# Value rows in whole 128-partition runs, one weight moved to an earlier block, one load queue, and a new order of steps

**Trace summary.** How to read it: one execution, slowest core, us unless ns; L and a number is a source line. 1 busy time by engine, 2 the same in 40 slices (tenths; PEclk the granted TensorE clock), 3 DMA queues, 4 the chain that set the end, 5 groups by cost and what they waited for, 6 DMA issues and landing times.

```text
span 107.0 us, 1879 instructions; the slowest of 8 cores (102.5 to 107.0 us)
## 1 busy us (share of the span) xinstructions
PE 90.4 (84%) x634; PEld 73.0 (68%) x634; DVE 55.5 (52%) x207; ACT 38.2 (36%) x102; POOL 12.1 (11%) x31
## 2 busy tenths in 40 slices
PE   6963999998990399849999988899996989999991
PEld 6951694455780298739979963339983978899980
DVE  0320126999551061387757274748155688946411
ACT  3020202757931000335443210576810348355210
POOL 6020002000000020020020132000002200064300
PEclk9995569999999755997699999999999999999999
DMA  2989999999999999998100000000000000000001
GB/s 43 236 265 294 287 299 307 195 227 232 159 234 250 408 402 301 279 256 252 54 0 0 6 3 0 0 0 0 6 3 0 0 0 0 6 0 0 0 0 49
DMA packets 5142, 13.52 MB, mean 126 GB/s; under 512 B 442, under 2 KB 2746, under 8 KB 4878
## 3 DMA queue, kind: packets, MB, share of 16 engines
q1 hardware_dynamic: 4846, 12.50, 42.7%
q10 hardware_dynamic: 288, 0.92, 3.7%
HBM read 13.28 MB, written 0.13 MB: 125 GB/s over the span
## 4 chain that ended last, share of the span: by engine, by line
PE 46%; DMA 17%; SPq 16%; DVE 13%; issue 4%; POOL 2%; ACT 0%; DVEq 0%
DMA third_w<-in_third_w 17%; PE ps L505 13%; PE ps L527 9%; PE ps L494 9%; SPq L401 6%; PE ps L477 5%; SPq L398 5%; PE ps L463 4%; SPq L392 4%; PE ps L469 3%; PE ps L656 2%; POOL rstd L439 2%; DVE hu L993 2%; DVE stats L782 1%; DVE sg L991 1%
## 5 line engine op out<-in xcount | busy, mean ns | idle before, releaser
L505 PE MATMUL ps<-xnT,up 128*128 128x112 f32 (+2 forms) x136 | 23.8, 325 | 0.1
L505 PEld LDWEIGHTS ps<-xnT,up 128*128 128x128 f32 (+1 forms) x136 | 21.3, 203 | 0.6 <-issue 0.2
L494 PE MATMUL ps<-rows,pT 125*64 125x128 f32 x192 | 14.4, 313 | 0.0
L494 PEld LDWEIGHTS ps<-rows,pT 125*64 125x64 f32 x192 | 12.7, 160 | 0.8 <-issue 0.2
L993 DVE SCALAR_TENSOR_TENSOR hu<-sg,ps 128x112 f32<-128x112 f32 (+2 forms) x34 | 10.1, 314 | 4.6 <-ACT sg L732 4.3
L477 PE MATMUL ps<-cols,qk 128*64 128x500 f32 x48 | 11.4, 595 | 0.8 <-DVE qk L1025 0.8
L527 PE MATMUL ps<-hu,down 128*128 128x112 f32 (+2 forms) x64 | 11.3, 318 | 0.2 <-DVE hu L993 0.2
L732 ACT ACTIVATE sg<-ps 128x224 f32<-128x224 f32 (+2 forms) x25 | 7.6, 316 | 10.1 <-PE ps L505 9.2
L527 PEld LDWEIGHTS ps<-hu,down 128*128 128x128 f32 (+1 forms) x64 | 9.8, 191 | 0.4 <-DVE hu L993 0.4
L439 POOL TENSOR_TENSOR rstd<-var,minus_half 128x1 f32<-128x1 f32 (+1 forms) x7 | 4.0, 571 | 51.2 <-DVE var L787 51.2
L681 ACT COPY xnT<-ps 128x128 f32<-128x128 f32 (+1 forms) x7 | 2.0, 280 | 21.2 <-PE ps L463 21.0
(11 more groups left out here) (138 smaller groups left out, 113.9 us busy)
## 6 DMA issues: line engine op xcount, KB each, us to landing
cols<-in_ctxT SPq DMA_DIRECT2D x6, 500.0 KB, 12.5
rows<-in_ctx SPq DMA_DIRECT2D x6, 448.0 KB, 17.3
up<-in_up SPq DMA_DIRECT2D x1, 1760.0 KB, 26.0
up<-in_up SPq DMA_DIRECT2D x1, 1280.0 KB, 20.2
down<-in_down SPq DMA_DIRECT2D x1, 896.0 KB, 27.1
second_w<-in_second_w ACTq DMA_DIRECT2D x1, 770.0 KB, 8.5
down<-in_down SPq DMA_DIRECT2D x1, 640.0 KB, 21.0
spread<-in_spread SPq DMA_DIRECT2D x1, 336.0 KB, 26.2
```

The lines of the kernel that those rows point to most:

```text
L494: mm = pe.matmul(bank[HALF * half:HALF * half + HALF, :], pT[0:BR, s, j, HALF * half:HALF * half + HALF], rows[0:BR, s, half, j, :], start ...
L505: mm = pe.matmul(ring(name)[0:M, part * n:part * n + n], up[layer][:, part, t * 128:t * 128 + M], xs, start=True, stop=True)
```

**Timings so far.**

| | before |
|---|---|
| time, median of three | 107.84 us (107.44 to 108.61) |
| span of the profiled execution, slowest core | 107.0 us (cores 102.5 to 107.0) |
| TensorE matmuls busy | 90.4 us (84%) |
| VectorE, ScalarE, GpSimd busy | 55.5, 38.2, 12.1 us |
| loaded from HBM | 13.28 MB, in the first half of the span |

**Reference program.**

```python
x = x + _L0_xattn_ref(_layernorm(x), ctx_1024, ...)   # both-way cross attention, gated
x = x + _L0_ffn_ref(_layernorm(x), ...)               # 8 experts, top 2, 2 shared
x = x + _L1_xattn_ref(ctx_1024, ctx_1024, _layernorm(x), wi, mask)
x = x + _L1_ffn_ref(_layernorm(x), ...)               # 8 experts, top 2, gated shared expert

# in _L0_xattn_ref
char2sub = softmax((char @ Wq_c.T + bq_c) @ (sub @ Wk_s.T + bk_s).T * scale) @ (sub @ Wv_s.T + bv_s)
sub2char = softmax((sub @ Wq_s.T + bq_s) @ (char @ Wk_c.T + bk_c).T * scale) @ (char @ Wv_c.T + bv_c)
sub2char = _interp_linear(sub2char, 56)
gate = sigmoid(concat(char2sub, sub2char) @ Wg.T + bg)
return gate * char2sub + (1 - gate) * sub2char
```

**Change tried.** The rows of a sample are loaded by one transfer of 128 partitions, a whole run of 6 KB for each (the last three partitions take rows that nothing reads), instead of three transfers of 2 KB pieces for each pair and one for its last 13 partitions. Only the last sample, which ends the tensor, is split in 112 and 13. A `sum` step waits for both samples of its pair. `WvsT` moves from the third weight block to the second, and `c2s` waits for the second. The second block's load moves from ScalarE's queue to SyncE's, behind two chunks of columns. The loads and the steps are reordered; the number of steps of each kind stays. In the new list the first scores come before `qs`, two of the four warming steps come much later, and `fuse:0` comes first.

```diff
@@ -55,8 +55,8 @@
 
 FIRST = dict(Wqc=D, Wks=D, ident=D, bq_c=1, bk_c=1, bq_s=1, bk_s=1)
 SECOND = dict(WqsT=D, WkcT=D, Wvc=D, Wvs=D, WgaT=D, WgbT=D, bv_s_cols=D, bv_c_cols=D, bv_c_row=D, bg_row=D,
-              bv_s_row=D, w_interp=2 * PAIRS, WvcT=D)
-THIRD = dict(WvsT=D, wi=D, wiT=D, router=2 * E + 1, gate_bias=E, least_lead=E * E)
+              bv_s_row=D, w_interp=2 * PAIRS, WvsT=D, WvcT=D)
+THIRD = dict(wi=D, wiT=D, router=2 * E + 1, gate_bias=E, least_lead=E * E)
 
 
 RING = 6
@@ -78,29 +78,30 @@
 
 
 STEPS = """
-    warm:4 warm:1 warm:3 warm:2 stats:0 norm:0 fuse:0 xnT:0 qs kc qk fuse:1 s2 s2exp rows score:0,0,1 max:0,0,1
-    score:0,0,0 max:0,0,0 penalty score:0,0,2 max:0,0,2 top:0,0 vc s2mix exp:0,0,0 score:0,1,1 max:0,1,1 exp:0,0,2
-    score:0,1,2 turn:0,0,2 max:0,1,2 turn:0,0,0 p2 exp:0,0,1 score:0,1,0 turn:0,0,1 sum:0,0,0 sum:0,0,1 max:0,1,0
-    top:0,1 exp:0,1,2 exp:0,1,1 exp:0,1,0 turn:0,1,1 any sum:0,0,2 anyrow turn:0,1,0 avg:0,0 turn:0,1,2 on:0,0 s2c
-    gate:0 c2s:0 mix:0 sum:0,1,0 sum:0,1,1 sum:0,1,2 stats:1,0 norm:1,0 xnT:1,0 avg:0,1 on:0,1 gate:1 c2s:1
...
+    fuse:0 xnT:0 warm:4 stats:0 norm:0 qk max:0,0,0 score:0,0,1 kc max:0,0,1 max:0,0,2 score:0,0,0 qs
+    score:0,0,2 top:0,0 warm:2 exp:0,0,2 s2 s2exp s2mix rows max:0,1,1 fuse:1 turn:0,0,2 score:0,1,1 vc
+    max:0,1,0 exp:0,0,0 score:0,1,0 score:0,1,2 exp:0,0,1 p2 turn:0,0,0 turn:0,0,1 sum:0,0,0 max:0,1,2 exp:0,1,0
+    sum:0,0,1 exp:0,1,2 exp:0,1,1 top:0,1 sum:0,0,2 any anyrow turn:0,1,0 turn:0,1,1 avg:0,0 turn:0,1,2 s2c
+    on:0,0 c2s:0 gate:0 mix:0 sum:0,1,0 sum:0,1,1 stats:1,0 avg:0,1 sum:0,1,2 norm:1,0 on:0,1 xnT:1,0 gate:1
+    c2s:1 mix:1 stats:1,1 hu:0,5,0 norm:1,1 tile:0,5,0 hu:0,1,0 tile:0,1,0 tile:0,0,0 warm:3 hu:0,0,0 tile:0,8,0
+    hu:0,8,0 warm:1 xnT:1,1 lg:0 softmax:0 rank:0 hu:0,8,1 tile:0,8,1 tile:0,0,1 gates:0 hu:0,0,1 tile:0,4
+    tile:0,7 tile:0,3 hu:0,4 hu:0,7 tile:0,2 gt:0 hu:0,3 tile:0,6 hu:0,2 innerd:0,4 hu:0,6 tile:0,9,0 tile:0,1,1
+    inner:0,1,0 down:0,4 hu:0,9,0 down:0,8,0 down:0,9,0 hu:0,1,1 innerd:0,5,0 inner:0,6 innerd:0,2,0 innerd:0,3
+    down:0,1,0 y:0,0 innerd:0,0 down:0,5,0 down:0,2,0 innerd:0,7 down:0,3 down:0,6 down:0,0 down:0,7,0
...
 """
 
 
@@ -324,8 +325,8 @@
         x_loaded = sem("x_loaded")
         sel_loaded = sem("sel_loaded")
         cols_loaded = [[sem(f"cols_loaded{s}{c}") for c in range(3)] for s in range(PAIRS)]
-        rows_loaded = [[sem(f"rows_loaded{s}{c}") for c in range(3)] for s in range(PAIRS)]
-        rest_loaded = [sem(f"rest_loaded{s}") for s in range(PAIRS)]
+        rows_loaded = [[sem(f"rows_loaded{s}{h}") for h in range(2)] for s in range(PAIRS)]
+        rest_loaded = sem("rest_loaded")
         stored = sem("stored")
 
         zeroed = sem("zeroed")
@@ -381,7 +382,7 @@
 
             return tile.rearrange("p (n q) -> p n q", q=HALF)[:, :, 0:S]
 
-        rows_dram = d["ctx"].rearrange("(p h) (r j) e -> p r h (j e)", h=2, j=BLOCKS)
+        rows_dram = d["ctx"].rearrange("s (r j) e -> (s r) (j e)", j=BLOCKS)
         cols_dram = d["ctxT"].rearrange("(p h) e n -> p e h n", h=2)
 
         block = ctx.enter_context(nc.Block())
@@ -392,29 +393,40 @@
                 sp.dma_start(cols[:, s].rearrange("p h j r -> p h (j r)")[:, :, c * CHUNK:(c + 1) * CHUNK],
                              cols_dram[s][:, :, c * CHUNK:(c + 1) * CHUNK]).then_inc(cols_loaded[s][c], 16)
 
-            def load_rows(s):
-
-                dst = rows[:, s].rearrange("p h j e -> p h (j e)")
-                sp.dma_start(dst[MAIN:BR], rows_dram[s][MAIN:BR]).then_inc(rest_loaded[s], 16)
-                for c in range(3):
-                    some = slice(4 * D * c, 4 * D * (c + 1))
-                    sp.dma_start(dst[0:MAIN, :, some], rows_dram[s][0:MAIN, :, some]).then_inc(rows_loaded[s][c], 16)
+            def load_rows(s, h):
+
+
+                first = (2 * s + h) * BR
+                n = 128 if first + 128 <= SAMPLES * BR else MAIN
+                sp.dma_start(rows[0:n, s, h].rearrange("p j e -> p (j e)"),
+                             rows_dram[first:first + n]).then_inc(rows_loaded[s][h], 16)
+
+            def load_rest():
+                sp.dma_start(rows[MAIN:BR, PAIRS - 1, 1].rearrange("p j e -> p (j e)"),
+                             rows_dram[SAMPLES * BR - BR + MAIN:SAMPLES * BR]).then_inc(rest_loaded, 16)
+
 
             sp.dma_start(first_w[:, :], d["first_w"]).then_inc(first_in, 16)
+            load_cols(0, 0)
+            load_cols(0, 1)
+            sp.dma_start(second_w[:, 0:n_second], d["second_w"]).then_inc(second_in, 16)
+            load_cols(0, 2)
             sp.dma_start(selT[:, :], d["selT"]).then_inc(sel_loaded, 16)
-            for c in range(3):
-                load_cols(0, c)
+            load_rest()
+            load_cols(1, 0)
+            load_cols(1, 1)
+            load_cols(1, 2)
+            load_rows(0, 0)
+            load_rows(0, 1)
             sp.dma_start(mask_u8[:, :], d["mask"]).then_inc(mask_in, 16)
-            for c in range(3):
-                load_cols(1, c)
-            load_rows(0)
-            load_rows(1)
+            load_rows(1, 0)
+            load_rows(1, 1)
+            sp.dma_start(up[0][:, :, :], d["up0"]).then_inc(up_in[0], 16)
             sp.dma_start(third_w[:, :], d["third_w"]).then_inc(third_in, 16)
-            sp.dma_start(up[0][:, :, :], d["up0"]).then_inc(up_in[0], 16)
             sp.dma_start(spread0[:, :, :], d["spread0"]).then_inc(spread_in[0], 16)
+            sp.dma_start(spread1[:, :, :], d["spread1"]).then_inc(spread_in[1], 16)
             sp.dma_start(down[0][:, :, :], d["down0"]).then_inc(down_in[0], 16)
             sp.dma_start(up[1][:, :, :], d["up1"]).then_inc(up_in[1], 16)
-            sp.dma_start(spread1[:, :, :], d["spread1"]).then_inc(spread_in[1], 16)
             sp.dma_start(down[1][:, :, :], d["down1"]).then_inc(down_in[1], 16)
 
             for s in range(PAIRS):
@@ -481,9 +493,10 @@
 
             def chunk_of_sum(layer, s, c):
                 if layer == 0:
-                    if c == 0:
-                        pe.wait_ge(rest_loaded[s], 16)
-                    pe.wait_ge(rows_loaded[s][c], 16)
+                    for h in range(2):
+                        pe.wait_ge(rows_loaded[s][h], 16)
+                    if s == PAIRS - 1:
+                        pe.wait_ge(rest_loaded, 16)
                 if layer == 1 and c == 0:
 
                     pe.wait_ge(y_read[s], 1)
@@ -627,13 +640,14 @@
                               ).then_inc(ring_filled, 1)
                 elif kind == "c2s":
                     s, = at
-                    pe.wait_ge(third_in, 16)
+                    pe.wait_ge(second_in, 16)
                     await_ring(pe, name, copied=[f"on0,{s}"])
                     products_of(name, [(0, D, onT[:, columns(span(s))], W["WvsT"])]).then_inc(ring_filled, 1)
                 elif kind == "lg":
 
                     layer, *pair = at
                     n, sl = E + layer, span(*pair)
+                    pe.wait_ge(third_in, 16)
                     await_ring(pe, name, copied=[f"xnT{2 * layer + 1},{s}" for s in pairs_in(sl)])
                     products_of(name, [(s * n, n, xnT[:, columns(span(s))], W["router"][:, layer * E:layer * E + n])
                                        for s in pairs_in(sl)]).then_inc(ring_filled, 1)
@@ -674,7 +688,6 @@
         @block.scalar
         def _(act):
             act.dma_start(x_in[:, :, :], d["x"]).then_inc(x_loaded, 16)
-            act.dma_start(second_w[:, 0:n_second], d["second_w"]).then_inc(second_in, 16)
 
             def copy(name, out):
                 act.wait_ge(ring_filled, filled(name))
@@ -934,6 +947,7 @@
                     score = lg[:, sl, 0:E]
                     sums = lsum[:, sl, 0:1 + layer]
                     dve.wait_ge(lg_exp, due("lg", *at))
+                    dve.wait_ge(third_in, 16)
                     if layer:
                         dve.tensor_scalar(lsum[:, sl, 1:2], lg[:, sl, E:E + 1], 1.0, None, ALU.add)
                     step(dve.tensor_reduce(lsum[:, sl, 0:1], score, X, ALU.add))
```

More of the change, by code:

```diff
@@ L86 @@
[L86 to L100, removed]
@@ L101 @@
-    innerd:1,10 hu:1,8 innerd:1,13 down:1,3 down:1,5 tile:1,12 hu:1,12 innerd:1,8 inner:1,12,1 inner:1,12,0
-    innerd:1,2 down:1,6 down:1,0 down:1,7 down:1,10 down:1,2 down:1,8 down:1,13 down:1,1 down:1,9,0 down:1,12,0
-    y:1,0 down:1,12,1 down:1,9,1 y:1,1 yT:1,0 yT:1,1
+    fuse:0 xnT:0 warm:4 stats:0 norm:0 qk max:0,0,0 score:0,0,1 kc max:0,0,1 max:0,0,2 score:0,0,0 qs
+    score:0,0,2 top:0,0 warm:2 exp:0,0,2 s2 s2exp s2mix rows max:0,1,1 fuse:1 turn:0,0,2 score:0,1,1 vc
+    max:0,1,0 exp:0,0,0 score:0,1,0 score:0,1,2 exp:0,0,1 p2 turn:0,0,0 turn:0,0,1 sum:0,0,0 max:0,1,2 exp:0,1,0
@@ new lines @@
+    inner:0,1,0 down:0,4 hu:0,9,0 down:0,8,0 down:0,9,0 hu:0,1,1 innerd:0,5,0 inner:0,6 innerd:0,2,0 innerd:0,3
+    down:0,1,0 y:0,0 innerd:0,0 down:0,5,0 down:0,2,0 innerd:0,7 down:0,3 down:0,6 down:0,0 down:0,7,0
```

(14 more changed lines are left out.)

**Predicted.** The prediction took TensorE, busy 84% of the span, to bound the kernel, with data limiting after the change. Its sum: 107.8 - 4.5 - 2.5 - 1.5 + 0.3 - 0.5 = 99.3 us, range 96 to 103 us.

**Effect.** New time over old: 0.926, so faster.

The changed kernel takes 100.25 us (median of 4 runs, 99.56 to 100.32), beside 108.22 us for the kernel before on the same chip. The ratio is 0.926, with a 95% interval of 0.919 to 0.933. The prediction was 99.3 us, in a range of 96 to 103. Stages are therefore compared by the medians of the eight cores in the profiled executions.

What follows compares the result with a forecast made beforehand.

Steps and rivals of the forecast that it cites:

- The wait for the weight goes: First block's value product: its 4.46 us wait for the third weight block goes once the weight is in the second block.
- The second pair's sums regain the clock, 2.5 us: Second pair's weighted sums, 48 matmuls in 5.39 us at reduced clock: should keep the high clock, saving another 2.5 us.
- The rows load at 300 GB/s: Value-row loads, 20 to 32 us: whole 6 KB runs on 128 partitions go at about 300 GB/s instead of about 200.
- they land by 30 us: All value rows in by 30 us, first up-projection block by 34; the chain wants them at about 30 and 35.
- the 0.3 us taken back for late loads: Loads of rows and first up-projection block: data then limits, so 0.3 us was added back to the time.
- The start gains 1.5 us: Kernel start: first scores no longer stand behind the 2.61 us wait for the second block; counted as 1.5 us.
- The later reordering gives 0.5 us: Later order of steps: its reordering was given a gain of 0.5 us.

**Why the total came out right, and where two steps were wrong.**

**The main cause.** The time fell from 108.2 to 100.25 us first of all because the value rows load at about 300 GB/s instead of about 200. They had held up all that stood behind them in the queue: the value weight (TensorE idled 4.46 us for it on the slowest core), the second pair's rows and the first up-projection block. With the row loads changed alone, the weight, the queue and the order of steps being as before, the first expert tile started 3.7 us earlier (median of eight cores, 42.0 to 38.3) and the kernel took 0.959 of its time, against 0.926 with the whole change. The second cause is the order behind the first expert tile, together with two warming steps (matmuls whose result nothing uses) in a 1.1 us gap. With rows and weight changed and the old order kept, the stretch from the first tile to the end took 62.2 us (median); with the new order from there on it took 59.5. These two make up the median core's 7.3 us (104.6 to 97.3): 4.3 before the first expert tile and 3.0 behind it.

**The wait for the weight goes: right, for a reason only half given.** The prediction took off 4.46 us because the weight moves to an earlier block. The wait went. But the weight moved alone left TensorE waiting for rows (0.47 and 0.86 us on one core) and for the up-projection block (0.35 us), and brought the first tile forward by about 1.5 us. The row loads alone cut the wait to 0.84 us at most. The 4.46 us are also those of the slowest core alone: over the eight cores of the kernel before the wait was 0.15 to 4.46 us, 2.4 in the median.

**The second pair's sums regain the clock, 2.5 us: right.** They took 5.39 us before and 2.84 after on the slowest core, 2.55 us less. It is no gain on every core: four of the eight cores of the kernel before already took 2.84 us there, and four took 4.51 to 5.39. It shows in the time because the slowest core is what is timed.

**The rows load at 300 GB/s: right; they land by 30 us: 1.7 us late, at no cost.** Measured were 281 to 309 GB/s, the rows in at 31.7 us and the up-projection block at 35.1, against 30 and 34 forecast. The chain wanted them later than forecast too, at 34.40 and 39.00 us instead of about 30 and 35, since the start had gained nothing. So the 0.3 us taken back for late loads was not lost: TensorE waits for neither. The Trainium skill, "DMA: Bandwidth & Descriptors", section "Why a DMA increments its semaphore by 16 and not by 1", says that a load from these queues uses the largest number of DMA engines, up to 16, that divides the outermost size of both its source and its destination; by that rule the 13-partition loads used 13 engines and those of 112 and 128 partitions all 16. The trace shows the 16 engines busy either way (DMA share 1.02 to 1.07 before and 0.98 to 1.01 after, from 20 to 32 us), so idle engines aren't what sets 200 and 300 GB/s apart. Whether it was the 2 KB pieces, the 112 partitions or the additional small loads was not tried and stays open.

**The start gains 1.5 us: wrong.** The first scores do begin earlier, by 5.4 us on the slowest core (16.67 to 11.27) and 3.9 in the median. But the first value sum starts 2.0 us later on the slowest core (25.89 to 27.90) and 0.3 later in the median. The step that failed was to count an earlier first score as an earlier sum. All scores of both pairs, the keys and the queries stand before that sum in either order, two warming steps now stand in the same stretch (1.49 and 0.94 us), and until about 18 us the work runs at half the clock: four score matmuls took 1.93 us there and 1.06 behind it. That an early first score is no early sum shows in the kernel before too: the core with the earliest first score, at 12.84 us, then stood 3.3 us for columns and began its sums at 27.87, while the slowest core began at 16.67 and 25.89. Nor would a faster TensorE have helped much: the interpolated context rows, which the queries need, land at 15.2 us on the new queue (3.1 + 12.1), and their product starts at 16.15. With the two late warming steps moved to the very start, the first scores began at 11.4 us and the first sum at 27.2 (medians of eight cores), against 11.2 and 26.6 without that.

**The later reordering gives 0.5 us: wrong, it gave 3.0.** The step that failed is the term of 0.5 us itself, for which the prediction gave no reason: it counted neither the work that the new order packs closer nor the clock that the old order lost. Two sizes can be told apart. Where the clock stayed full, the stretch behind the first tile took 61.4 us in the old order (with the row loads changed alone) and 59.5 in the new: 1.9 us by order. With the weight moved alone, and with weight and rows, such cores took 61.0 to 61.2 and 61.6 us, so this size is 1.5 to 2.1 us. About 0.9 of it lies before the second layer's first score (19.6 and 18.7 us after the first tile) and 0.9 in the last feed-forward layer. The rest, 1.2 us, is clock. In the old order TensorE idled 1.1 us for the second pair's normalised x, just before its transpose and router product. On all eight cores of the kernel before the granted clock then fell from full speed (2.4 GHz) to half (1.2 GHz), and the stretch took 62.6 us. On its slowest core these rows show the gap, and then the clock of the stretch behind it (0.69, a mean over both levels):

```profile
47.57 0.33 PE L463 MATMUL ps<-first_w,xn 128*128 128x128 f32 x1 [1.12 <-DVE xn L793]
...
48.00:52.00 4.00, 3.70 (x17) 3.55 (x18) 3.32 (x19) 2.21 (x5) 0.00 (x0) 0.69 0.72 215
```

The new order fills that gap with two warming steps, and the stretch took 59.4 to 59.7 us on all 16 cores of two kernels. The fillers cost nothing: from the first tile to the router product it was 3.80 us with them and 3.93 without. Without them, in the new order, four of eight cores kept the clock and took 59.5 us and four took 61.2 to 62.9. The old order with the fillers was not run, so what they alone would save there is not shown. The Trainium skill, "TensorE: Matmul & The Clock Gate", section "Part 1: The HAM clock gate", says that half rate is the default state and activity releases it; by that rule an idle gap risks the clock of the work behind it. The trace agrees on some cores and not on others: behind the same gap of 1.1 us, 24 like matmuls took 7.12 us on one core and 4.17 on another.

**The sum.** The prediction had 8.2 us for the part before the first expert tile and 0.5 for the part behind it, 8.7 in all. Taken from 107.8 us that is 99.1, not the 99.3 that it wrote down. The slowest core of the profiled executions shows 5.5 and 3.0, 8.5 in all (107.0 to 98.5 us), and the measured time fell by 8.0 (108.22 to 100.25). The total is close by luck, because two errors nearly cancel: the first part was over-counted by 2.7 us (the start by 3.5, of which small terms gave back 0.8) and the second under-counted by 2.5.

**What to carry to other kernels.**

When an engine waits for the last block of a load queue, first look at the GB/s of the stretch in front of it: a slow transfer shape ahead delays everything behind it, and mending it can bring more than moving the block does: here 3.7 us before the first tile against 1.5. A queue and the order of steps that consumes it must be changed together: the new queue with the old order took 111.38 us, more than the kernel before. Behind a gap of even 1 us read the granted clock on all cores, not on the slowest alone: filler matmuls in such a gap cost nothing here and made the cores alike, while the same fillers at the start brought nothing.

**What the runs showed of the hardware that was not expected.**

Whether a 1.1 us gap costs the clock differs from core to core, and no run shows what decides it. In the new order without the two fillers, in one execution, the clock stayed full on four cores and fell on four; two of these lost 1.7 us and two 3.3.

The granted clock of a profile can read 1.00 where TensorE runs at half speed. In the changed kernel every stretch up to 20 us reads 1.00, yet the slowest core has this row:

```profile
8.77 1.06 PE L481 MATMUL ps<-xnT,fused 128*128 128x256 f32 x2
```

With the two late warming steps of the changed kernel moved to the very start, core 3 shows the same pair at the same length, and a granted clock of 0.50:

```profile
8.46 1.06 PE L481 MATMUL ps<-xnT,fused 128*128 128x256 f32 x2
...
8.00:12.00 4.00, 3.21 (x14) 2.22 (x12) 0.61 (x2) 0.00 (x0) 0.00 (x0) 0.50 0.96 289
```

Where the start was warm the pair was shorter; core 3 of the kernel before, at a granted clock of 1.00:

```profile
10.71 0.59 PE L469 MATMUL ps<-xnT,fused 128*128 128x256 f32 x2
```

In a kernel that starts without warming steps ahead of its first work, the first stretches are better judged by the durations of like matmuls. The Trainium skill, "TensorE: Matmul & The Clock Gate", section "Part 1: The HAM clock gate", warns that the clock events of a trace have been seen to be unreliable; these rows agree.
